# Moving one piece of probabilities times values to the next group of an attention pipeline

**Trace summary.** How to read it: one execution, slowest core, us unless ns; L and a number is a source line. 1 busy time by engine, 2 the same in 40 slices (tenths; PEclk the granted TensorE clock), 3 DMA queues, 4 the chain that set the end, 5 groups by cost and what they waited for, 6 DMA issues and landing times.

```text
span 217.2 us, 4139 instructions
## 1 busy us (share of the span) xinstructions
PE 202.7 (93%) x1254; PEld 150.6 (69%) x1254; DVE 172.8 (80%) x501; ACT 132.4 (61%) x372; POOL 60.0 (28%) x153
## 2 busy tenths in 40 slices
PE   7997999859999999999999999999999999999950
PEld 3675799749865877768587776858677685867630
DVE  5898669876698879688887969888796988878585
ACT  2633410516695868777786877778587777857400
POOL 6480002710133313230531323053132205200111
PEclk9969999965599999999999999999999999999995
DMA  5759400000001045018105501810451171010003
GB/s 142 213 117 368 154 5 0 3 0 2 0 0 56 4 125 191 28 57 236 53 6 129 190 25 50 245 54 5 119 177 51 56 237 54 5 48 25 29 9 88
DMA packets 20536, 18.22 MB, mean 84 GB/s; under 512 B 6042, under 2 KB 16419, under 8 KB 20515
## 3 DMA queue, kind: packets, MB, share of 16 engines
q1 hardware_dynamic: 19986, 17.70, 27.4%
q10 hardware_dynamic: 528, 0.26, 0.4%
HBM read 17.19 MB, written 0.77 MB: 83 GB/s over the span
## 4 chain that ended last, share of the span: by engine, by line
PE 75%; DVE 10%; DMA 4%; issue 4%; ACT 2%; SPq 1%; POOL 1%; POOLq 0%; DVEq 0%; ACTq 0%
PE bank L875 59%; PE bank L1058 15%; DMA gate_sb<-L_cond_w_gate_dram 2%; DMA inv_wide<-inv_dram 1%; DVE hidden L624 1%; DMA inv_dram<-inv_rows 1%; POOL rstd L389 1%; ACT hidden L558 1%; DVE score L648 1%; DVE headsT L808 1%; DVE q_both L719 1%; POOLq L60 0%; DVE stats L691 0%; DVE x_sb L831 0%; PE bank L1000 0%
## 5 line engine op out<-in xcount | busy, mean ns | idle before, releaser
L558 ACT ACTIVATE hidden<-neg_s,neg_max 128x512 f32<-128x512 f32 (+3 forms) x128 | 70.7, 554 | 27.5 <-DVE neg_max L785 27.2
L785 DVE CUSTOM_DVE_ANT_0 neg_s<-bank,bias_sb,neg_null_now 128x512 f32<-128x512 f32 (+3 forms) x128 | 66.4, 548 | 22.4 <-PE bank L875 21.7
L1058 PE MATMUL bank<-ident,hidden 128*128 128x128 f32 x320 | 49.1, 277 | 0.2 <-ACT hidden L558 0.2
L875 PE MATMUL bank<-k_hi,q_both 128*128 128x512 f32 (+3 forms) x128 | 47.4, 375 | 1.3 <-DVE k_lo L731 1.3
L875 PE MATMUL bank<-probsT,v_sb 128*64 128x512 f32 (+3 forms) x256 | 44.6, 451 | 0.0
L875 PEld LDWEIGHTS bank<-k_hi,q_both 128*128 128x128 f32 x128 | 25.2, 197 | 22.5 <-issue 13.0
L875 PE MATMUL bank<-k_lo,q_one 65*128 65x512 f32 (+3 forms) x128 | 39.1, 335 | 0.0
L1058 PEld LDWEIGHTS bank<-ident,hidden 128*128 128x128 f32 x320 | 36.7, 142 | 3.2 <-ACT hidden L558 0.5
L263 ACT ACTIVATE probsT<-bank 128x512 f32<-128x512 f32 x40 | 23.7, 594 | 11.8 <-PE bank L1058 11.4
L265 DVE COPY probsT<-bank 128x512 f32<-128x512 f32 x40 | 27.4, 685 | 1.4 <-PE bank L1058 1.4
L875 PEld LDWEIGHTS bank<-k_lo,q_one 65*128 65x128 f32 x128 | 25.5, 199 | 1.0 <-issue 0.2
(11 more groups left out here) (153 smaller groups left out, 257.1 us busy)
## 6 DMA issues: line engine op xcount, KB each, us to landing
bias_sb<-fside_16xSxS_dram SPq DMA_DIRECT2D x8, 512.0 KB, 5.3
inv_wide<-inv_dram SPq DMA_DIRECT2D x30, 128.0 KB, 2.9
bias_sb<-fside_16xSxS_dram SPq DMA_DIRECT2D x8, 384.0 KB, 4.5
bias_sb<-fside_16xSxS_dram SPq DMA_DIRECT2D x8, 256.0 KB, 3.9
bias_sb<-fside_16xSxS_dram SPq DMA_DIRECT2D x8, 128.0 KB, 3.0
wq_sb<-L_cond_Wq_dram SPq DMA_DIRECT2D x1, 512.0 KB, 3.5
wo_sb<-L_cond_Wo_dram SPq DMA_DIRECT2D x1, 512.0 KB, 9.1
out_dram<-x_sb SPq DMA_DIRECT2D x4, 128.0 KB, 1.8
```

The costliest lines, as they stand in the source:

```text
L558: nc.scalar.activation(probs[:, b, h, at_t[t]:at_t[t] + w], neg_s[:, (b + i) % 2, off:off + w], ACT.Exp, bias=neg_max[:, b, h * QT + t:h * ...
L785: nc.vector.tensor_tensor_reduce(out=neg_s[:, (b + i) % 2, off:off + w], in0=S_BANK[(b + i) % 2][:, off:off + w], in1=bias_sb[:, par, h, a ...
L875: return nc.tensor.matmul(o, a, b, start=start, stop=stop, skip_group_check=loose)
L1058: last = nc.tensor.transpose(T_BANK[(b + i) % 2][:, cols(c)], probs[:, b, h, at:at + P], ident[:])
```

**Starting point.**

- time, median of 3 runs: 218.51 us (216.71 to 219.71)
- profiled execution: its time, its span: 218.94 us, 217.2 us
- TensorE matmuls busy: 202.7 us (93%)
- VectorE busy: 172.8 us (80%)
- ScalarE busy: 132.4 us (61%)
- weighing matmuls (bank<-probsT,v_sb): 256, 44.6 us
- VectorE's copies of transposed blocks (L265): 40, mean 685 ns
- chain that ended last: TensorE 75% of the span, VectorE 10%

**Reference program.**

```python
q = (xn @ Wq).reshape(b, n, H, DH).transpose(0, 2, 1, 3) * scale
k, v = ...                                   # one head, shared, plus one "null" key and value
sim = jnp.einsum('bhid,bjd->bhij', q, k) + bias
sim = jnp.where(causal_mask, neg, sim)
sim = jnp.where(mask_p[:, None, None, :], sim, neg)
attn = jax.nn.softmax(sim, axis=-1)
out = jnp.einsum('bhij,bjd->bhid', attn, v)
out = out.transpose(0, 2, 1, 3).reshape(b, n, INNER) @ Wo
return layernorm(out, g_out)
```

**Patch.** Piece 1 of a group is issued on TensorE in slot 0 of the group after next, ahead of piece 2, and no longer in slot 4 of the next group. Only the last group (its pieces run in the drain) keeps piece 1 in slot 4. The other engines' programs are unchanged.

```diff
                         if drain and (b, i) == (0, 3):
                             inverse_wide()
-                        if i >= 3 and one:
+                        if i >= 3 and one and (i == 3 or drain):
                             weigh_values(*one, i - 3)
                         if i == 0 and two:
+                            if not (drain and b == 1):
+                                weigh_values(*two, 1)
                             weigh_values(*two, 2)
```

**Outcome.** Slower: a run takes 1.1% more time than it did.

The changed kernel took 222.61 us (median of 5 runs, 220.06 to 225.29) against 218.79 us for the kernel before in the same comparison: ratio 1.011, 95% interval 1.006 to 1.016. It is slower, by about 1%. The ratio leaves out the two longest executions of the changed kernel, 225.29 and 224.68 us, which count as disturbed. The execution of 224.68 us (span 223.0 us) is the profiled one; it had two stretches of half clock in the attention stage.

The account below looks back on a forecast made before the run. The prediction took TensorE to bound the attention stage. Switches saved 5.0 us at most, waits gave back about 1 us, a net 4 us: 218.5 - 4 = 214.5 us, range 212.0 to 218.6 us.

Parts of the forecast that it names:

- The kernel is bound by TensorE and its bursts follow without idle time: Attention stage: TensorE is busy 93% of the span without idle time, so only changed switches or waits can gain.
- Two costs of switching between kinds of burst are saved, 0.33 us a group, 5.0 us in all: Slot 4's transposes save 0.18 us a group, joined pieces about 0.15 us; over 15 groups 5.0 us at most.
- Waits that come with the earlier scores cost about 1 us: Slot 0's scores and transposes reuse banks freed around VectorE's reduction; both fit by 0.1 to 0.2 us, losing about 1 us.
- The strongest way to be slower: VectorE is late by 0.5 us in each of 15 groups: VectorE's reduction before slot 1 ends late; TensorE stalls 0.5 us against 0.2 us saved: 223 us; over 2% slower, chance 0.06.

**Why the prediction was wrong.**

**The main cause.** The prediction was 214.5 us, faster; the kernel took 222.61 us, ratio 1.011. The first scores of each pair of heads need q_one, a copy of their queries that GpSimd makes behind the causal mask of the next bias, and that mask waits for the bias DMA. The change asks for these scores 1.5 us earlier and leaves q_one where it was, so TensorE stalled at six of the seven changes of pair, for 0.3 to 1.4 us each in an execution at full clock. With q_one copied before the mask and nothing else altered, the changed kernel took 213.67 us against 219.41 us; with the bias load issued earlier instead, 213.77 us. Each of the two edits turned the loss of 1% into a gain of 2.5%.

**How far the request moved.** Times are counted from the query matmuls in the pair's first group (PE, xnT_hi by wq_hi). In the kernel before, at the change of pair with the least room:

```profile
147.66 0.47 PE L875 MATMUL bank<-xnT_hi,wq_hi 128*128 128x512 f32 x1
...
161.11 1.49 POOL L383 TENSOR_SCALAR_AFFINE_SELECT bias_sb<-bias_sb 128x256 f32<-128x256 f32 x4 [3.88 <-DMA bias_sb<-fside_16xSxS_dram]
...
162.54 1.35 POOL L458 CAST q_one<-q_both 64x512 fp32r<-64x512 f32 x2
...
163.99 0.49 PE L875 MATMUL bank<-k_hi,q_both 128*128 128x512 f32 x1
```

q_one ended at 163.89, that is 16.23 us after the marker, and TensorE used it at 16.33, 0.1 us later. A stalled TensorE also restarts 0.1 us behind q_one's end, so here nothing at all was left. At another change of pair of the same kernel there was more:

```profile
180.62 1.35 POOL L458 CAST q_one<-q_both 64x512 fp32r<-64x512 f32 x2
...
183.00 0.50 PE L875 MATMUL bank<-k_hi,q_both 128*128 128x512 f32 x1
```

That is 183.00 - 181.97 = 1.03 us; the six changes of pair from 80 to 185 us had 0.20, 0.65, 0.38, 0.81, 0.10 and 1.03 us. In the changed kernel (the execution of 224.68 us), with the marker at 110.03, TensorE was ready at 124.83 (14.80 us) and q_one ended at 126.71 (16.68 us). The request came 16.33 - 14.80 = 1.53 us earlier: 1.02 us because the burst left slot 4, and the rest, 0.5 us, by the switches saved. That is more than the room at every one of the six. q_one hardly moved: it ended 15.3 to 16.2 us behind the marker before, and 15.0 to 16.1 us in the changed kernel at full clock, because the mask ahead of it waits for the DMA (20.6 us in six waits before, 25.6 us in six after, in the execution of 224.68 us).

**Step by step.**

- *The kernel is bound by TensorE and its bursts follow without idle time.* Right as a reading. But it says only that every input was in time, not by how much. Nor did the waits of the kernel before name this one: no wait of TensorE for q_one stands among them.
- *Two costs of switching between kinds of burst are saved, 0.33 us a group, 5.0 us in all.* Right. The transposes gave way 0.17 us sooner and the joined burst took 0.16 us less. Every group without a stall went from 9.51 to about 9.17 us. With the stalls taken away (q_one copied before the mask) the kernel was 219.41 - 213.67 = 5.7 us faster than the one before (5.5 us by the ratio, 4 to 7 us by its interval).
- *Waits that come with the earlier scores cost about 1 us.* This step failed. It priced two waits, both of them on VectorE freeing a bank, and left out the third condition of the same scores: the queries of the pair, q_one among them. That wait gave back 5.9 us over twelve groups. The VectorE waits cost nothing: its reduction was 0.21 us ahead where 0.2 us was estimated, and with the stalls gone all groups from 71 to 181 us took at most 9.18 us.
- *The strongest way to be slower: VectorE is late by 0.5 us in each of 15 groups.* A stall of TensorE it was, but VectorE did not make it, and only the change of pair has it. The 223 us worked out for this rival lies near the measured 222.61 us by chance.

**The balance.** Distance between the query matmuls of successive groups, in us, over twelve groups of the changed kernel in the execution of 220.02 us, at full clock (first at 71.12, last at 186.94): 9.14, 10.23, 9.18, 9.74, 9.18, 10.58, 9.18, 10.43, 9.17, 10.35, 9.17, 9.47. Every second one carries the stall, 0.3 to 1.4 us. The sum is 115.8 us. The kernel before took 185.71 - 71.55 = 114.2 us for the same twelve, and the changed kernel with q_one copied before the mask 181.07 - 71.14 = 109.9 us. So 4.2 us was won, 5.9 us was given back, and 1.7 us is left as loss. This accounts for the shortest execution only. Three others of the same comparison took 222.83 to 223.05 us, 2.8 us or more above it, and were not profiled; whether longer stalls, half clock or both fill that gap stays open. With either of the two edits that free q_one, every execution took between 213.19 and 214.24 us, so that part of the loss goes away with the stalls too.

**The clock, in one profile of two.** In the profiled execution of 224.68 us two of the groups took 12.75 and 12.49 us. Each had one of the two longest stalls. Stage by stage around the stall that ended at 126.80 (the clock is the number ahead of the DMA share):

```profile
119.20:126.80 7.60, 5.87 (x40) 4.46 (x39) 6.72 (x21) 6.14 (x18) 2.66 (x7) 1.00 0.62 178
126.80:128.50 1.70, 1.70 (x8) 1.18 (x10) 0.76 (x2) 0.01 (x1) 0.38 (x2) 0.64 0.00 0
128.50:130.00 1.50, 1.50 (x8) 0.70 (x10) 0.00 (x0) 1.39 (x4) 0.04 (x1) 0.50 0.05 11
```

and for the other one, first a line of the timeline and then the stretch behind it:

```profile
167.71 0.47 PE L875 MATMUL bank<-k_hi,q_both 128*128 128x512 f32 x1 [1.45 <-issue]
...
167.70:170.00 2.30, 2.29 (x10) 1.43 (x12) 0.76 (x2) 0.65 (x2) 0.39 (x2) 0.62 0.03 7
```

TensorE idled 1.73 us, and the granted clock then fell from full (2.4 GHz) to half (1.2 GHz); the joined burst took 2.64 us there against 1.52 us. Over the group this is 12.75 - 9.17 = 3.58 us, of which the stall itself is 126.80 - 124.83 = 1.97 us and the other 1.6 us goes with the clock. The Trainium skill, "TensorE: Matmul & The Clock Gate", section "Loop structure matters more than you think", says that the loop nest decides whether matmuls stay warm, that is at the full clock, and gives a long wait for a DMA ahead of the matmuls as the bad form. This profile agrees for its two longest stalls, 1.73 and 1.45 us, with the wait for the bias DMA passed on through GpSimd. A long stall was not always followed by it: with q_one made late in the kernel before, the clock stayed at 1.00 behind a stall of 1.54 us. So these runs show that half clock stood behind two stalls, and not that the stalls brought it.

**Half the change, and the old order made late.** Moved only into groups whose scores do not need the late q_one, the piece gave 217.37 us against 219.41 us, ratio 0.992 (0.989 to 0.996): a gain, from 7 of the 15 moves. And with q_one made 1.3 us later in the kernel before, the time rose to 225.22 us against 219.32 us. The joined burst is good in itself; the price lies in when the first scores of a pair ask for their queries.

**What to carry to other kernels.**

When work is moved away from in front of an instruction, list every semaphore that this instruction waits for, and read from the trace when each was signalled, not only those that show up as waits: here the one that was 0.1 to 1.0 us ahead showed in no list of waits. Read it at several places, since one place gives only one of these numbers. Then follow a late signal back through its engine's program order: GpSimd, busy 28% of the span, was late because it stood waiting for a DMA ahead of a copy that did not need that DMA. A reorder that is worth nothing today can be what lets the next change pay: in the kernel before, q_one copied ahead of the mask gave 218.78 us against 219.41 us, ratio 1.002 (0.998 to 1.006), no difference outside noise.

**What the runs showed that was not expected.**

- Half clock stood behind idle times of 1.73 and 1.45 us in one execution (0.64 and then 0.50 behind the first), while behind one of 1.54 us, in another kernel, the clock stayed full.
- The profile has "issue" where TensorE waited for GpSimd: the five idle times in the changed kernel all stood under "issue", and only the end of q_one, 0.1 us ahead of each restart, told what they waited for.
- Around the switch from four transposes to another kind of burst, 0.17 us hangs on what comes next: 0.55 us ahead of a weighing burst (64 columns of weights), 0.38 us ahead of scores (128 columns). What makes the difference was not tested.
